# A mixture of eight linear experts: tokens stationary, the weights of two experts moving

## The diff under test

One function takes the place of the three blocks. The tokens are now the stationary operand, a tile of 128 at a time, and the weights of two experts move past them as 512 columns. The result of each pair lies in one bank of a ring of six, tokens on the partitions; VectorE takes it from there, expert by expert, with the gate as a scalar for each partition, and adds it up in SBUF. The sums of four tiles are turned back to channels by products with the identity, on top of the bias product, and added to the residual. All weights are loaded at the start; ScalarE rounds weights and inputs, GpSimd takes the rest of the weights, VectorE that of the inputs. The logits come from eight products with the (padded) gate weights stationary, 512 tokens moving, each chunk in its own 32 partitions.

```diff
-def gate(core, name, src, rows, weight, bias, mode, gT, gate_dram, weights, select_bias=None):
-def experts(core, name, weights, kind, w, gT, gate_dram, src, parts=None, rows=P, ...):
+def linear_mixture(core, name, w):
...
             @block.gpsimd
             def _(pool):
+                norm.pair_squares(pool)
+                for n in range(PAIRS * KT):
+                    q, k = divmod(n, KT)
+                    pool.wait_ge(w_high.sem, w_high.at(n + 1))
+                    nc.gpsimd.tensor_tensor(w_lo[:, q, k], raw[:, q, k], w_hi[:, q, k].bitcast(F32),
+                                            ALU.subtract).then_inc(w_low.sem, 1)
             @block.tensor
             def _(pe):
+                def products(t, q):
+                    n = t * PAIRS + q
+                    if t == 0:
+                        pe.wait_ge(w_low.sem, w_low.at((q + 1) * KT))
+                    if t % CT == 0 and q == 0:
+                        pe.wait_ge(x_low.sem, x_low.at(t // CT + 1))
+                    if n >= RING:
+                        pe.wait_ge(taken.sem, taken.at(n - RING + 1))
+                    of = slice(t * P, (t + 1) * P)
+                    out = ps[:, n % RING, :]
+                    for k in range(KT):
+                        nc.tensor.matmul(out, x_hi[:, k, of], w_hi[:, q, k], start=(k == 0), stop=False, skip_group_check=True)
+                        nc.tensor.matmul(out, x_hi[:, k, of], w_lo[:, q, k], start=False, stop=False, skip_group_check=True)
+                        mm = nc.tensor.matmul(out, x_lo[:, k, of], w_hi[:, q, k], start=False, stop=(k == KT - 1),
+                                              skip_group_check=True)
+                    mm.then_inc(product_done.sem, 1)
...
+                def put_out(c):
+                    pe.wait_ge(mixed.sem, mixed.at((c + 1) * CT))
+                    pe.wait_ge(gates_moved.sem, gates_moved.at(NCH))
+                    if c >= 1:
+                        pe.wait_ge(added.sem, added.at(c))
+                    for k in range(KT):
+                        nc.tensor.matmul(ps[:, OUT_BANK + k, :], b2[:, k * P:(k + 1) * P], gT[:, tokens(c)], start=True, stop=False,
+                                         skip_group_check=True)
+                        for t in range(CT):
+                            mm = nc.tensor.matmul(ps[:, OUT_BANK + k, t * P:(t + 1) * P], acc[:, c % 2, t, k * P:(k + 1) * P],
+                                                  core.ident[:], start=False, stop=True, skip_group_check=True)
+                    mm.then_inc(out_done.sem, 1)
+
+                norm.means(pe)
+                norm.variances(pe)
+                norm.spreads(pe)
+                pe.wait_ge(gate_loaded.sem, gate_loaded.at(16 * len(gate_loads)))
+                pe.wait_ge(norm.normed.sem, norm.normed.at(NCH))
+                for k in range(KT):
+                    for c in range(NCH):
+                        mm = nc.tensor.matmul(ps[c * ROWS:(c + 1) * ROWS, GATE_BANK, :], wg[:, k, :], xn[:, k, tokens(c)],
+                                              start=(k == 0), stop=(k == KT - 1), skip_group_check=True)
+                mm.then_inc(logitsT_done.sem, 1)
+                products(0, 0)
...
+                for t in range(1, NT):
+                    for q in range(PAIRS):
+                        products(t, q)
+                        if t == 2:
+                            turn_gates(q)
+                    if t % CT == 0:
+                        put_out(t // CT - 1)
+                put_out(NCH - 1)
             @block.scalar
             def _(act):
...
+                act.wait_ge(w_loaded.sem, w_loaded.at(16 * len(w_loads)))
+                for q in range(PAIRS):
+                    for k in range(KT):
+                        nc.scalar.copy(w_hi[:, q, k], raw[:, q, k]).then_inc(w_high.sem, 1)
+                round_up(0)
+                round_up(1)
...
             @block.vector
             def _(dve):
...
+                def take(t, q):
+                    n = t * PAIRS + q
+                    c, row = divmod(t, CT)
+                    to = acc[:, c % 2, row, :]
+                    dve.wait_ge(product_done.sem, product_done.at(n + 1))
...
                     for j in range(2):
+                        e = 2 * q + j
+                        y = ps[:, n % RING, j * D:(j + 1) * D]
+                        if e == 0:
+                            do(nc.vector.tensor_scalar(to, y, p[:, t, 0:1], None, ALU.mult))
+                            continue
+                        ins = nc.vector.scalar_tensor_tensor(out=to, in0=y, scalar=p[:, t, e:e + 1], in1=to, op0=ALU.mult, op1=ALU.add)
+                        if j == 0:
+                            do(ins)
+                    ins.then_inc(taken.sem, 1)
+                    dve.wait_ge(taken.sem, taken.at(n + 1))
...
+                norm.centre(dve)
+                norm.scale(dve)
+                rest(0)
+                rest(1)
+                choose()
+                for t in range(NT):
+                    for q in range(PAIRS):
+                        take(t, q)
+                    if t == 2:
+                        rest(2)
+                    if t == 5:
+                        rest(3)
+                    if t % CT == 1 and t > CT:
+                        add_output(t // CT - 1)
+                add_output(NCH - 1)
...
 def stage_L0_ffn(core, name, w, a):
-    with ExitStack() as stack:
-        gT, gate_dram, weights = mixture_buffers(core, name, stack, "linear", w)
-        layernorm(core, name + "_ln", core.x, core.xn, preload=weights.loads(0))
-        gate(core, name + "_gate", core.xn, P, w["gate_w"], w["gate_b"], "threshold", gT, gate_dram, weights)
-        experts(core, name, weights, "linear", w, gT, gate_dram, core.xn)
+    linear_mixture(core, name, w)
```

More of the change, by code:

```diff
@@ L1576, in gate @@
     NT = T // P
-    kt = src.shape[1]
-    eps = 1e-8 if mode == "top2_eps" else None
-    with Stage(core, name) as st:
-        wg = st.buf("wg", [P, kt, E])
-        bg = st.buf("bg", [P, E])
-        sb = st.buf("select_bias", [P, E])
-        p = st.buf("p", [P, NT, E])
[L1584 to L1599, removed]
+    CT = CH // P
@@ new lines, in linear_mixture, with tokens @@
+    PAIRS = E // 2
+    RING = 6
+    ROWS = P // NCH
+    OUT_BANK = 6
+    GATE_BANK, LOGIT_BANK = 6, 7
+    with Stage(core, name) as st:
+        norm = Norm(st, core.x, core.xn)
+        raw = st.buf("raw", [P, PAIRS, KT, 2 * D])
+        w_hi, w_lo = st.buf("w_hi", [P, PAIRS, KT, 2 * D], F32R), st.buf("w_lo", [P, PAIRS, KT, 2 * D], F32R)
+        x_hi, x_lo = st.buf("x_hi", [P, KT, T], F32R), st.buf("x_lo", [P, KT, T], F32R)
+        wg, bg, b2 = st.buf("wg", [P, KT, ROWS]), st.buf("bg", [P, E]), st.buf("b2", [E, D])
+        logitsT = st.buf("logitsT", [P, CH])
+        warm = st.buf("warm", [P, 1])
+        p = st.buf("p", [P, NT, E])
+        over = st.buf("over_threshold", [P, NT, E])
+        stat, none = st.buf("stat", [P, NT]), st.buf("none_over", [P, NT])
+        gT = st.buf("gatesT", [E, T])
+        acc = st.buf("mixed", [P, 2, CT, D])
+        gate_loads = [(wg[:], w["gate_w"].rearrange("(k p) e -> p k e", p=P)),
+                      (bg[:], w["gate_b"].rearrange("(o e) -> o e", o=1).to_broadcast([P, E])), (b2[:], w["b2"])]
+        w_loads = [(raw[:, q, k].rearrange("p (e n) -> p e n", e=2), w["w2"][2 * q:2 * q + 2, k * P:(k + 1) * P, :].rearrange("e p n -> p e n"))
+                   for q in range(PAIRS) for k in range(KT)]
+        gate_loaded, w_loaded = st.count("gate_loaded"), st.count("w_loaded")
+        w_high, w_low, x_high, x_low = (st.count(k) for k in ("w_high", "w_low", "x_high", "x_low"))
+        logitsT_done, logitsT_moved, logits_done = st.count("logitsT_done"), st.count("logitsT_moved"), st.count("logits_done")
+        shifted, exped, weighted = st.count("shifted"), st.count("exped"), st.count("weighted")
+        gates_turned, gates_moved = st.count("gates_turned"), st.count("gates_moved")
+        product_done, taken, mixed = st.count("product_done"), st.count("taken"), st.count("mixed")
+        out_done, added = st.count("out_done"), st.count("added")
+        chain = st.chain("chain")
+        xn = core.xn
+        def tokens(c):
+            return slice(c * CH, (c + 1) * CH)
@@ L1604, in _ @@
             def _(sp):
[L1605 to L1610, removed]
@@ L1611, in _ @@
-                sp.wait_ge(stored.sem, stored.at(16))
-                sp.wait_ge(loaded.sem, loaded.at(16 * n_loads))
+                for to, of in w_loads:
+                    sp.dma_start(to, of).then_inc(w_loaded.sem, 16)
+                for to, of in gate_loads:
+                    sp.dma_start(to, of).then_inc(gate_loaded.sem, 16)
+                sp.wait_ge(w_loaded.sem, w_loaded.at(16 * len(w_loads)))
+                sp.wait_ge(gate_loaded.sem, gate_loaded.at(16 * len(gate_loads)))
@@ L1614, in _ @@
             @block.gpsimd
             def _(pool):
```

(116 more changed lines are left out.)

258 lines of the change are left out of this document (removed).

## The computation

```python
x = x + _L0_ffn_ref(_layernorm(x, axis=-1), gate_w, gate_b, expert_w, expert_b)

def _L0_ffn_ref(inputs, gate_w, gate_b, expert_w, expert_b):   # E = 8 experts of 256 x 256
    gate_logits = softmax(x @ gate_w + gate_b, axis=-1)
    selected = (gate_logits >= 0.1)
    weights = gate_logits * selected
    wsum = sum(weights, axis=-1, keepdims=True)
    weights = weights / where(wsum == 0, 1, wsum)
    out = 0
    for e in range(E):
        out = out + weights[:, e:e + 1] * (x @ expert_w[e] + expert_b[e])
    return out
```

## The kernel as it stood

| what | value |
|---|---|
| median of 3 runs | 2619.48 us (2616.71 to 2630.46) |
| the profiled execution | 2610.55 us, span 2608.7 us |
| TensorE busy over the span | 2247.0 us, 86% |
| VectorE busy | 1340.3 us, 51% |
| ScalarE busy | 1033.2 us, 40% |
| mean granted TensorE clock | 0.913 of full speed |

### One profiled run, no edit

One profiled execution on the slowest core, in us unless ns is written; L12 is line 12 of the kernel. 1 busy time (PEld: TensorE's weight loads), 2 busy tenths in 40 slices (PEclk: granted clock), 3 DMA queues, 4 the chain that ended last, 5 costly groups with the idle time before them and its releaser, 6 DMA issues. The chain is left out here.

```text
span 2608.7 us, 45066 instructions
## 1 busy us (share of the span) xinstructions
PE 2247.0 (86%) x18252; PEld 1656.9 (64%) x18252; DVE 1340.3 (51%) x1683; ACT 1033.2 (40%) x1802; POOL 480.7 (18%) x337
## 2 busy tenths in 40 slices
PE   5899979879897878986987599997899897799994
PEld 3566657667565554333365499996666665599993
DVE  3455536749585871328877422223677686311114
ACT  2566646524353443531155112121556564233331
POOL 1323220011231000001100122221444200122221
PEclk7899999969897999998999699998899998699996
DMA  7999960012000001004200566664100001455542
GB/s 218 321 319 335 330 175 1 5 62 97 25 2 20 1 13 37 1 1 106 58 1 1 209 226 217 224 223 147 44 2 2 18 1 75 184 184 181 184 146 101
DMA packets 210229, 293.21 MB, mean 112 GB/s; under 512 B 18632, under 2 KB 190296, under 8 KB 197352
## 3 DMA queue, kind: packets, MB, share of 16 engines
q1 hardware_dynamic: 202544, 269.91, 32.2%
q0 software_dynamic: 7488, 20.46, 2.3%
HBM read 209.92 MB, written 71.24 MB: 108 GB/s over the span
## 5 line engine op out<-in xcount | busy, mean ns | idle before, releaser
L2635 PE MATMUL psum<-L_ffn_tile_in,L_ffn_first 128*128 128x128 f32 x2964 | 347.3, 277 | 0.0
L2635 PEld LDWEIGHTS psum<-L_ffn_tile_in,L_ffn_first 128*128 128x128 f32 x2964 | 341.0, 194 | 0.1
L2673 PE MATMUL psum<-L_ffn_second,L_ffn_places 128*128 x1092 | 248.8, 380 | 1.2 <-DVE L_ffn_tile_out L2959 0.7
L2673 PEld LDWEIGHTS psum<-L_ffn_second,L_ffn_places 128*128 128x128 f32 x1092 | 201.7, 190 | 26.0 <-issue 2.0
L624 ACT COPY L_xattn_probsT<-psum 77x512 f32<-77x512 f32 x256 | 135.4, 577 | 81.2 <-PE psum L503 81.2
L2777 ACT ACTIVATE L_ffn_places<-psum,L_ffn_first 128x128 f32<-128x128 f32 x312 | 89.0, 368 | 189.6 <-PE psum L2635 189.6
L2597 POOL DMA_INDIRECT L_ffn_out_rows<-L_ffn_tile_out,L_ffn_put_at x78 | 77.0, 987 | 436.4 <-ACT L_ffn_tile_out L2784 223.8
L503 PE MATMUL psum<-identity,L_xattn_probs 128*77 128x128 f32 x1024 | 140.4, 281 | 16.6 <-ACT L_xattn_probsT L624 16.5
L2959 DVE TENSOR_SCALAR L_ffn_tile_out<-psum,L_ffn_slot 128x256 f32<-128x256 f32 x39 | 18.9, 484 | 248.7 <-PE psum L2673 248.7
L503 PEld LDWEIGHTS psum<-identity,L_xattn_probs 128*77 128x77 f32 x1024 | 117.0, 150 | 36.4 <-ACT L_xattn_probs L617 20.4
L1265 POOL TENSOR_TENSOR L_attn_scores<-L_attn_scores,L_attn_max 128x1024 f32<-128x1024 f32 (+1 forms) x32 | 87.7, 2750 | 230.4 <-DVE L_attn_max L1530 230.4
(11 more groups left out here) (438 smaller groups left out, 4589.2 us busy)
## 6 DMA issues: line engine op xcount, KB each, us to landing
L_ffn_first<-in_L_ffn_first SPq DMA_DIRECT2D x39, 1408.0 KB, 6.4
L_ffn_first<-in_L_ffn_first SPq DMA_DIRECT2D x39, 1028.0 KB, 4.9
rel_scores<-L_attn_by_distance SPq DMA_DIRECT2D x16, 1024.0 KB, 9.4
L_attn_scores<-rel_scores SPq DMA_DIRECT2D x16, 1024.0 KB, 7.7
rel_probs<-L_attn_probs SPq DMA_DIRECT2D x16, 1024.0 KB, 8.6
L_attn_probs_by_distance<-rel_probs SPq DMA_DIRECT2D x16, 1024.0 KB, 7.5
L_attn_lagged<-L_attn_projected SPq DMA_DIRECT2D x64, 140.0 KB, 3.2
rel_scores<-L_attn_by_distance SPq DMA_DIRECT2D x16, 512.0 KB, 8.6
```

The source lines that it names most:

```text
L2635: mm = nc.tensor.matmul(ps[:, bank, o:o + P], first[:, i % W1_BUFS, src[k]:src[k] + P], xT[:, i % 2, k, :], start=(k == 0), stop=(k == KT ...
L2673: mm = nc.tensor.matmul(ps[:, Y_BANK, 0:D], h[:, i % 2, m, :], second[:, bass.ds(e * (MT * D) + m * D, D)], start=(m == 0), stop=(m == MT ...
```

## Expected

TensorE was to bound: from the norm's end at about 533 us, logits, products, transposes, outputs and end reach about 659 instead of 680, less perhaps 4. That gains 25 us, giving 2594 us, between 2579 and 2608.

## On the chip

Run time went down by 1.1%.

The changed kernel takes 2590.04 us (median of 4 runs, 2583.42 to 2599.18) against 2618.1 us for the kernel before in the same comparison: the ratio is 0.9893, with a 95% interval of 0.9864 to 0.9922, or 28 us. The profiled execution of the changed kernel was its longest, 2599.18 us with a span of 2597.3 us.

The account below looks back on a forecast made before the run.

Parts of the forecast that it names:

- That TensorE would bound: First layer's expert products: VectorE's passes take some 70 us with their waits, off the path, so TensorE sets the length.
- the amount of expert products stays the same: First layer's mixture: again 384 matmuls of 512 columns, at 0.23 us each, 88 us.
- the prediction named ScalarE: Inside each step of the old expert products: the change removes the waits for ScalarE; no separate size given.
- The price of a take: VectorE's 128 passes of 256 columns from PSUM: 0.484 us each by the nearest row.
- the rival by which a dependent take of 1 us makes VectorE the bound and the kernel slower: Takes of 256 columns: about 1 us each, VectorE bounds with 128 us, kernel 2628 us; chance of slower 0.05.
- The logits, put at 8 us: Gate, after the norm: 8 wide products, 16 passes like the bias product's, 8 us.
- The start of the products at half clock, put at 3 us: Start of the 384 expert products: 3 us added to their 88 us for a start at half clock.
- The turning of logits and gates, 4 us: Transposes in the changed mixture part: 4 us of the sum.
- The four outputs, 18 us: Mixture outputs: each a quarter of the bias product plus as many columns for turning sums, some 4.5 us each.
- The end, 5 us: End of the mixture part: last takes, last addition and border, 5 us.
- kinder clock and overlap: Whole mixture part: perhaps 4 us less than the sum where clock and overlap are kinder.
- The norm, which the sum took as unchanged: Ahead of the gate: the sum starts from the norm's end at about 533 us of the span.

## Review

### Why the prediction came near, and which of its terms was off

The main cause: the expert products start 3.3 us after the norm, where they started 35.9 us after it. The gates are now needed only when a product is taken from PSUM, so TensorE multiplies while VectorE chooses. With the new products kept and only the old gate put back in front of them (narrow logits, choice, turning, trip through memory), the kernel took 2607.2 us, the kernel before 2606.8 us on the same chip: a ratio of 1.0 (0.9977 to 1.0023), where the change as a whole measured 0.9893. The part's 133.5 us became 159.6 us by that alone, against 164.7 before the change.

Point by point:

- **That TensorE would bound, and that the amount of expert products stays the same: right.** TensorE was busy for all of a stretch of 102.5 us at full clock, VectorE for 71.9 us of it. There are 384 products before and after, about 0.227 us apart at full clock in both. Without the outputs between them they took 87.5 us instead of 95.7, since TensorE no longer waited 5.1 us for VectorE in the steps (the prediction named ScalarE) and its start at half clock was shorter; the outputs cost as much more than the old bias product, 18.9 us against 10.6.
- **The price of a take (VectorE's pass that weights a product by its gate and adds it up), 0.484 us for 256 columns: right.** The takes measured 483 and 484 ns, with the earlier take as an operand too, so the rival by which a dependent take of 1 us makes VectorE the bound and the kernel slower did not come about.
- **The logits, put at 8 us: off.** They took 3.2 us. The term counted 16 passes one after the other. Eight more such products, all into the same 32 partitions, took 7.5 us; spread over four groups of 32 they took 3.2 us at a granted clock of 0.59 and, in another execution, 1.9 us at 1.00. So the term was right for a form that the change does not use. The Trainium skill, in TensorEngine Tiling (Array Packing), section Theoretical Speedup, gives up to 4 times for a small dimension of at most 32; the runs agree: 7.52 us at a clock of 0.94 are 7.07 us of full clock, and 7.07 / 1.92 = 3.7.
- **The start of the products at half clock, put at 3 us: off by about 2.5.** After the wide logits only the first matmuls were spaced wider, and the rate was full from 541.3 us on, 0.9 us after the start. With narrow logits ahead it was half for 3.9 us. The Trainium skill, in TensorE: Matmul & The Clock Gate, Part 1, says that "the default state is throttled, and activity releases the throttle"; the trace agrees in that the granted clock was 0.59 over the logits' stretch and 1.00 over the next 102.5 us. Being busy in the records was not enough by itself: through 13.3 us of narrow products without a gap the granted clock was 0.50.
- **The turning of logits and gates, 4 us: 2.2 us.**
- **The four outputs, 18 us: right in sum.** Three took 4.3 us each between the products; the last took 6 us, since the clock fell while it ran (0.54 over its last 3.9 us).
- **The end, 5 us: 2.7 us.** The wait for the last takes was 1.2 us, the last addition and the border 1.5.

From the norm's last chunk the prediction counted 126 us, less perhaps 4 for kinder clock and overlap; the trace has 115.0. The norm, which the sum took as unchanged, took 1.2 us more (18.5 instead of 17.3). The part gained 31.2 us instead of the predicted 25. The measured median gained 28 us, and the predicted 2594 us lay 4 above it, partly because the later code ran at a lower clock in two of the four executions: so near a hit is in part luck, and no proof of the single terms. In a second set of runs the medians were 33 us apart (2583.1 against 2616.4, ratio 0.9894).

### What to carry to other kernels

Ask of each factor at which point of the chain it is needed: a weight for each token commutes with the matrix product, and moved from the product's input to its output it takes the whole gate off the path, here 26 us of 31 together with the narrow form of its logits. It pays only if the engine that applies it there has room, which the nearest row tells in advance (0.484 us for each take, 128 of them, against TensorE's 102 us). When narrow products stand on the path, make the small matrix the stationary operand, spread over column groups: the time from the norm to the first expert product was 13.6 us with narrow logits and 3.3 with wide ones, and the products behind them were at full clock after 0.9 us instead of 3.9.

### What the runs showed that was not expected

- The four groups of 32 columns ran beside one another even for fp32 operands, which take two passes each: 1.92 us for 16 passes at a granted clock of 1.00, against 7.52 us in one group at 0.94.
- Through 64 narrow products the records count TensorE as busy for all of 13.3 us, and yet its granted clock stayed at 0.50; the expert products behind them began at that level, 0.52 over the first 4 us.
- Code that a change does not touch can take 14.8 us more or less from one execution of the same kernel to the next, where the rows differ in the granted clock (0.86 or 0.93 in the cross-attention) and not in the number of matmuls or the other engines' work. A single profile, or a single pair of spans (11.4 us apart here where the part differed by 31.2 us), would have told a wrong size; the changed part's own length, 133.5 and 133.2 us in the two profiles, hardly differed.
